# The first-tail patch of four graph layers runs beside the last groups, and the last norms come in three parts

### Which function is being tuned?

```python
def _sage_conv(x, src, dst, Wl, Wr, b, n_nodes):
    msgs = x[src]
    summed = segment_sum(msgs, dst)
    cnt = segment_sum(ones, dst)
    agg = summed / maximum(cnt, 1.0)[:, None]
    return agg @ Wl + x @ Wr + b              # three of these, relu between

h = maximum(_layernorm(x), 0.0);  x = x + sage(sage(sage(h)))
...
copy_sum = segment_sum(feat_n[src], dst)      # the fourth such layer
inner_sum = segment_sum(feat_n[src] * feat_n[dst], dst)
rst = (copy_sum @ w1 + inner_sum @ w2) * rsqrt(in_deg)
h = maximum(_layernorm(x), 0.0)
```

### What does the change do?

In the diff sp, pool, dve, pe and act are SyncE, GpSimd, VectorE, TensorE and ScalarE. The patch has no barrier ahead of it in the four layers. GpSimd gathers the patch rows when the last chunk's totals have landed and scatters when the last stores have; it doesn't wait for a barrier before the next layer's gathers, but for the scatters. TensorE makes the carry after the last group's transposes (with the last two chunks of layers 0 and 1 written out behind the loop). VectorE makes the patch's operands ahead of the last norms, and ScalarE puts the patch's result into a place of its own ahead of them. The last chunk's norms come in three parts of 12, 8 and 8 rows.

```diff
+        LAST_PARTS = ((0, 3 * G4), (3 * G4, 2 * G4), (5 * G4, 2 * G4))
+        NORMS_OF_LAYER = CHUNKS - 1 + len(LAST_PARTS)
+        FIRST_OUT = flat[2][:, 12 * C:12 * C + D]
+        FIRST_RESID = VB[:]
...
-        LAST_PARTS = ((0, 5 * G4), (5 * G4, 2 * G4))
...
             for k, layer in enumerate(LAYERS):
                 layer_program(k, layer)
-                barrier()
                 patched(layer, 1 + (k >= 2))
                 barrier()
...
-                after(layer)
+                if k == 0:
+                    after(layer)
                 gathers(layer, states[k][0:2 * ROWS, :], srcq, lambda i, it, b: pool.wait_ge(s_scan, before[layer, "scan"] - 1 + i))
 
-                after(layer + " patch")
+                if normed:
+                    gather(FIRST_RESID, by_row(resid[k - 2]), at_tail, ROWS - 1, s_patch)
+                pool.wait_ge(s_copied, before[layer, "group"] + GROUPS * (CHUNKS - 1))
+                gather(HH[:, 0, D:D2], states[k][0:2 * ROWS, :], at_tail, ROWS - 1, s_patch)
+                for b in range(2):
+                    pool.wait_ge(s_tot[b], before[layer, "tot"] + 16 * (TURNS + 1))
                 gather(R[:, 0, 0:D], by_row(total[k + 1]), at_tail, ROWS - 1, s_patch)
-                gather(HH[:, 0, D:D2], states[k][0:2 * ROWS, :], at_tail, ROWS - 1, s_patch)
+                for b in range(2):
+                    pool.wait_ge(s_st[b], before[layer, "st"] + 16 * (1 + normed) * TURNS)
                 if normed:
-                    gather(XB[:, 0, 0:D], by_row(resid[k - 2]), at_tail, ROWS - 1, s_patch)
-                    pool.wait_ge(s_done, before[layer, "done"] + CHUNKS + 2)
+                    pool.wait_ge(s_done, before[layer, "done"] + NORMS_OF_LAYER + 1)
...
+                if k < 3:
+                    pool.wait_ge(s_patched, before[layer, "patched"] + 16 * (1 + normed))
...
+                def patch():
+                    dve.wait_ge(s_patch, before[layer, "patch"] + 16 * (2 + normed))
+                    dve.wait_ge(s_carry, before[layer, "carry"] + 1)
+                    step(tt(R[:, 0, 0:D], R[:, 0, 0:D], PS[:, 3, 0:D], ALU.add))
+                    first_operands(k).then_inc(s_ready, 1)
...
                     step.reset()
+                    patch()
                     dve.wait_ge(s_res[1], before[layer, "res"] + 16 * TURNS)
                     dve.wait_ge(s_done, before[layer, "done"] + CHUNKS - 1)
                     for part, (first, n) in enumerate(LAST_PARTS):
...
-                step.reset()
-                barrier()
-
-                dve.wait_ge(s_patch, before[layer, "patch"] + 16 * (2 + normed))
...
+                if not normed:
+                    step.reset()
+                    patch()
...
+                def beside(i, g):
+                    if k >= 2:
+                        early_nodes(i, g)
+                    if isinstance(i, int) and i == CHUNKS - 1 and g == GROUPS - 1:
+                        carry(layer, D, C * D)
...
-                    paired(pe, TURNS, counted)
+                    paired(pe, TURNS - 1, counted)
+                    for i in range(CHUNKS - 2, CHUNKS):
+                        counted(i, i // 2, i % 2)
...
-                barrier()
-                carry(layer, D, C * D)
                 turn(layer, CHUNKS, 0, 0, 1)
                 multiply(layer, CHUNKS, 0, 0, *how, n=1)
...
+                def first_row():
+                    copy(layer, CHUNKS, 0, 0, 1)
+                    multiplied(layer, CHUNKS, 0)
+                    act.activation(FIRST_OUT, PS[:, 6, 0:D], ACT.Relu if k < 2 else ACT.Identity).then_inc(s_out, 1)
...
+                    first_row()
                     normed_last()
...
-                barrier()
-                copy(layer, CHUNKS, 0, 0, 1)
-                put(layer, CHUNKS, 0, 0, 1, free=None)
+                    first_row()
```

More of the change, by code:

```diff
@@ L395, in build_program @@
             plan(layer, ld=TURNS * 16, res=normed * TURNS * 16, st=(1 + normed) * TURNS * 16, tot=TURNS * 16, gath=TURNS * 16 * G4,
-                 scan=CHUNKS, ready=GROUPS * CHUNKS + 1, group=GROUPS * CHUNKS + 1, done=(CHUNKS + 2) * normed, ln=normed, carry=1,
+                 scan=CHUNKS, ready=GROUPS * CHUNKS + 1, group=GROUPS * CHUNKS + 1, done=(CHUNKS + len(LAST_PARTS)) * normed, ln=normed, carry=1,
                  patch=(2 + normed) * 16, patched=(1 + normed) * 16)
@@ L406, in build_program @@
             BAR[name] = len(BAR)
-            BAR[name + " patch"] = len(BAR)
         for name in ("att1", "soft1", "sum1", "sum1 patch", "att2", "soft2", "sum2", "sum2 patch"):
@@ L640, in layer_program @@
                         early_nodes(CHUNKS * (k - 2) + i)
-                    sp.wait_ge(s_done, before[layer, "done"] + CHUNKS + 1)
+                    sp.wait_ge(s_done, before[layer, "done"] + NORMS_OF_LAYER)
                     states_out(CHUNKS - 1, 1)
@@ L911, in _ @@
                 if k < 3:
-                    scatter(O[:, 0, 0:D], states[k + 1], to_tail, ROWS - 1, s_patched)
+                    scatter(FIRST_OUT, states[k + 1], to_tail, ROWS - 1, s_patched)
                 else:
-                    scatter(O[:, 0, 0:D], states[3], to_tail4, 3 * ROWS - 1, s_patched)
+                    scatter(FIRST_OUT, states[3], to_tail4, 3 * ROWS - 1, s_patched)
                 if normed:
-                    scatter(XB[:, 0, 0:D], by_row(resid[k - 1]), to_tail, ROWS - 1, s_patched)
+                    scatter(FIRST_RESID, by_row(resid[k - 1]), to_tail, ROWS - 1, s_patched)
+                if k < 3:
+                    pool.wait_ge(s_patched, before[layer, "patched"] + 16 * (1 + normed))
             after("att1")
@@ L1395, in new_states @@
                 stats_ = RSTATS[:, some]
-                at = RNORMS + (k - 2) * (CHUNKS + 1) + part
+                at = RNORMS + (k - 2) * NORMS_OF_LAYER + part
                 dve.wait_ge(s_out, before[layer, "group"] + AHEAD + GROUPS * i + (first + n) // G4)
@@ L1414, in new_first @@
             def new_first(layer):
-                o, xb = O[:, 0, 0:D], XB[:, 0, 0:D]
+                o, xb = FIRST_OUT, FIRST_RESID
                 step(tt(xb, xb, o, ALU.add))
@@ L1533, in _ @@
                     paired(dve, TURNS, turn)
-                step.reset()
-                barrier()
-                dve.wait_ge(s_patch, before[layer, "patch"] + 16 * (2 + normed))
-                dve.wait_ge(s_carry, before[layer, "carry"] + 1)
-                step(tt(R[:, 0, 0:D], R[:, 0, 0:D], PS[:, 3, 0:D], ALU.add))
-                first_operands(k).then_inc(s_ready, 1)
+                if not normed:
+                    step.reset()
+                    patch()
                 if normed:
@@ L2018, in early_nodes @@
                         node_unit(*units[g])
-                made = products(layer, *how, beside=early_nodes if k >= 2 else None)
+                def beside(i, g):
[3 more added lines that the diff above has]
+                        carry(layer, D, C * D)
+                made = products(layer, *how, beside=beside)
                 def counted(i, it, b):
@@ L2376, in scaled @@
                             last.then_inc(s_rscaled, 1)
-                normed_at = RNORMS + (k - 2) * (CHUNKS + 1)
+                normed_at = RNORMS + (k - 2) * NORMS_OF_LAYER
                 def deviations(count, first, n):
```

### What did one profiled run look like?

How to read it: one execution, slowest core, us unless ns; L and a number is a source line. 1 busy time by engine, 2 the same in 40 slices (tenths; PEclk the granted TensorE clock), 3 DMA queues, 4 the chain that set the end, 5 groups by cost and what they waited for, 6 DMA issues and landing times. The chain is left out here.

```text
span 5787.0 us, 73805 instructions
## 1 busy us (share of the span) xinstructions
PE 3709.5 (64%) x19719; PEld 2514.4 (43%) x19719; DVE 3909.2 (68%) x14049; ACT 2746.9 (47%) x6856; POOL 3902.0 (67%) x4002
## 2 busy tenths in 40 slices
PE   5997888888178878886776555467758756560000
PEld 3554555555155555554554344446546523330000
DVE  8997999999444444444554566566669877787553
ACT  5996677777311111112565576522226677780000
POOL 7777777777677767776775777477730077745777
PEclk9999999999555555565566566577778978885555
DMA  2212444332133333334554445433226768862221
GB/s 55 55 48 84 138 158 160 128 116 97 59 95 102 102 92 108 102 96 129 153 161 154 126 143 157 138 102 97 90 93 250 275 119 136 134 135 110 96 95 50
DMA packets 414875, 685.45 MB, mean 118 GB/s; under 512 B 283647, under 2 KB 290054, under 8 KB 409220
## 3 DMA queue, kind: packets, MB, share of 16 engines
q1 hardware_dynamic: 281038, 550.53, 26.9%
q0 software_dynamic: 129216, 130.96, 13.5%
q10 hardware_dynamic: 4342, 0.79, 0.1%
HBM read 310.94 MB, written 373.78 MB: 118 GB/s over the span
## 5 line engine op out<-in xcount | busy, mean ns | idle before, releaser
L792 POOL DMA_INDIRECT G<-states,srcq x1568 | 1510.5, 963 | 490.1 <-issue 476.9
L2295 ACT COPY AT<-PS 128x512 f32<-128x512 f32 (+1 forms) x494 | 285.3, 583 | 1332.6 <-PE PS L1964 783.6
L1472 DVE SCALAR_TENSOR_TENSOR R<-R,same,G 128x64 f32<-128x64 f32 x1568 | 447.7, 285 | 632.1 <-DMA G<-states,srcq 516.8
L1949 PE MATMUL PS<-ident,HH 128*128 128x128 f32 x1964 | 437.7, 368 | 520.7 <-DVE HH L1379 282.9
L1949 PEld LDWEIGHTS PS<-ident,HH 128*128 128x128 f32 x1964 | 315.7, 193 | 634.3 <-DVE HH L1379 313.2
L1964 PEld LDWEIGHTS PS<-WD,AT 128*128 128x128 f32 x2358 | 476.5, 300 | 170.5 <-issue 170.2
L870 POOL DMA_INDIRECT out_nodes<-O,dstq x392 | 395.4, 1009 | 226.5 <-issue 121.2
L1964 PE MATMUL PS<-WD,AT 128*128 128x64 f32 x2358 | 529.6, 398 | 0.0
L792 POOL DMA_INDIRECT EE<-node_info,srcq x392 | 391.2, 998 | 128.5 <-issue 128.5
L792 POOL DMA_INDIRECT PG<-in_x,rs_dst x392 | 390.4, 996 | 119.5 <-issue 119.5
L792 POOL DMA_INDIRECT PG<-in_x,rs_src x392 | 374.8, 956 | 132.7 <-issue 132.7
(11 more groups left out here) (477 smaller groups left out, 10048.5 us busy)
## 6 DMA issues: line engine op xcount, KB each, us to landing
states<-O SPq DMA_DIRECT2D x70, 896.0 KB, 3.6
HH<-states SPq DMA_DIRECT2D x56, 896.0 KB
total<-R SPq DMA_DIRECT2D x56, 896.0 KB, 3.6
XB<-resid SPq DMA_DIRECT2D x42, 896.0 KB
states<-HH SPq DMA_DIRECT2D x28, 896.0 KB, 3.7
G<-states,srcq POOLq DMA_INDIRECT x1568
resid<-XB SPq DMA_DIRECT2D x28, 896.0 KB, 7.0
xl_of_src<-O SPq DMA_DIRECT2D x14, 1792.0 KB, 6.8
```

Of the source, the lines that this page charges most:

```text
L792: return pool.indirect_dma_start(to, None, table_, bass.IndirectOffsetOnAxis(ap=idx, axis=0)).then_inc(signal, 16)
L1472: row = dve.scalar_tensor_tensor(out=R[:, b, j * D:(j + 1) * D], in0=row_before, scalar=same[:, bass.ds(i * C + j, 1)], in1=G[:, b, j * D: ...
L1949: last = pe.transpose(PS[:, 4 + k, q * P:(q + 1) * P], HH[:, b, (g * G4 + q) * D2:(g * G4 + q + 1) * D2], ident[:])
L2295: act.copy(AT[:, k, 0:n * P], PS[:, 4 + k, 0:n * P]).then_inc(s_copied, 1)
```

### How long did it take before?

| what | value |
|---|---|
| median of 3 runs | 5766.99 us (5753.44 to 5777.74) |
| the profiled execution | 5788.9 us, its span 5787.0 us |
| busy: TensorE, VectorE, ScalarE, GpSimd | 64%, 68%, 47%, 67% |
| mean granted TensorE clock | 0.732 of full |
| layer 0, last chunk to next layer | store issued 2107.01 us, next gather 2120.59 us |
| end of layer 3 | last store issued 3740.39 us, next phase 3760.28 us |
| store of totals (896 KB), median from issue to landing | 3.6 us |

### Did it help?

The kernel needs nearly the same time, 0.48% less.

The changed kernel takes 5732.6 us (median of 20 runs, 5719.98 to 5762.65), the kernel before 5759.96 us (20 runs, 5744.46 to 5786.18). The ratio is 0.9952, with a 95% interval of 0.994 to 0.9964: 27 us less, 0.48%. It is faster, and just inside the bound of 0.5%. The profiled execution, at 5762.65 us (5760.9 us of span), is the slowest of its 20 runs, and that of the kernel before took 5788.9 us; single runs of one kernel differ by more than the change is worth. So what the traces say is read stage by stage, and the sizes of whole runs are taken from the sets of runs and not from single ones.

The account below looks back on a forecast made before the run. It took the kernel to stand in serial seams at the four layers' ends, no engine busy, latency bare. Layers 0 and 1 give 14 us, layers 2 and 3 17: 31 of 5767, so 5736 us, range 5718 to 5755.

Parts of the forecast that it names:

- the bound of 0.5%: Whole kernel: line between outcomes; chances were faster by over 0.5% 0.55, within 0.5% 0.42, slower by over 0.5% 0.03.
- The stretch behind the last store: Ends of the four layers: only scatters and landing stay; 7.2 us removed in layers 0 and 1 each, 10.5 in 2 and 3.
- What is given back in layers 2 and 3: Last norms: VectorE's patch waits for the totals' gather, so the last store comes 1.5 to 2 us later per layer.
- the third part adds a round trip: Last norms, layers 2 and 3: the third part shortens the first, yet adds a VectorE-ScalarE round trip of about 1 us.
- the time from the gather of the totals to VectorE's add that reads it: Patch in layers 2 and 3: 3.9 us from gather to reader, taken from layer 0; the patch ends about 3726.
- writing out TensorE's last chunks costs nothing: Layers 0 and 1: peeled turns on TensorE should cost nothing, since GpSimd's gathers pace those layers.
- The way to a slowdown: Layers 2 and 3: late totals' store, norms slip over 10.5 us, TensorE stalls at loop exits; about 5780 us, chance 0.03.

### Why was the prediction right, and where its terms were off?

**The main cause.** The kernel gained 27 us (ratio 0.9952, interval 0.994 to 0.9964) because the gathers, matmuls and copies that patch one row in each partition, which stood one behind the other after the last store of each of four layers, now run while the last groups and stores do. The number that shows it: from the last store of states to the next phase the traces have 13.58, 13.58, 24.93 and 20.49 us before, and 6.76, 6.76, 13.88 and 10.36 after, 34.8 us less. Putting the old order back in layers 0 and 1 alone brought 13.5 us back, nearly half of the 29.2 us that the four layers gained in the traces.

**The stretch behind the last store: right.** The prediction took 7.2 us for layers 0 and 1 and 10.5 for 2 and 3, 35.4 in all, by leaving only the scatter of the patched row and its landing behind that of the store. Measured: 6.8, 6.8, 11.1 and 10.1, 34.8 in all. What stays is 2.46 us from scatter to next gather in layer 0 and 3.9 us for two scatters in layer 3, where 2.6 and 3.7 were forecast (the 3.7 counted to SyncE's first load, which comes 0.2 us ahead of the gather; so counted 3.7 were measured too). The Trainium skill, in "DMA: Bandwidth & Descriptors", section "Anatomy of one DMA — SWDGE (gpsimd) path", puts the fixed cost of a DMA that GpSimd issues at about 2.0 us, most of it the confirmation that the data landed; by its fit of 2.0 us plus bytes over 436e3, an estimate for the 32 KB of one row in each of 128 partitions is 2.1 us. The trace agrees within 0.4 us, with its 2.46 us. The same page says in "Two DMAs through the same engine are not ordered" that a DMA that reads bytes which an earlier DMA writes can see stale data, and that the ordering a kernel has is the completion semaphore. By that the scatter's landing has to be waited for ahead of the next gather, as this kernel does; no run here leaves the wait out.

**What is given back in layers 2 and 3: the step that was off.** The prediction put the last store of states 1.5 to 2 us later in each, since VectorE waits for the gather of the totals at the patch and the third part adds a round trip. In layer 3 it came 0.4 us sooner (22.81 us after the store of totals instead of 23.24). Two terms were mis-sized. The first is the time from the gather of the totals to VectorE's add that reads it: 3.9 us were taken from the kernel before, where VectorE waited there for a second gather behind the first. In the changed kernel the other gathers go out ahead of it, and it is 2.5 us. So VectorE's wait (5.85 us) was no longer than the one for ScalarE's output that it replaced (5.97 us), and the norms began 0.6 us later than before, where the forecast had the patch end 2.4 us later. All told the patch costs 1.4 us: with it behind the norms the store came after 21.40 us. The second is the third part, which wins more than its round trip. Alone in the kernel before, it brought the store from 23.24 to 21.41 us: the first part's square root ran 2.5 us sooner, and the further round trip took 0.7 us and not the forecast 1. 1.8 won and 1.4 lost leave 0.4.

**Layers 0 and 1: a small term not forecast.** The last store of states comes 0.43 us later after that of the totals (11.70 for 11.27), and with carry and patch behind the barrier again it was 11.28. The forecast that writing out TensorE's last chunks costs nothing held, as they were written out in that run too. TensorE now does the carry (two matmuls, 0.63 us) between the last groups, which is the likely price.

**Layer 2.** The trace of the changed kernel gave back 5.1 us between totals and last states, where 1.5 to 2 were forecast. 4.5 of them were there at the store of the last chunk but one, whose rows the patch doesn't touch, and the lag began at the fifth of the 14 chunks. It goes with the granted TensorE clock, which was 0.55 and 0.54 over that chunk and the one before it (near the lower level, 1.2 GHz), where the trace before has 0.69 and 0.54. A trace of nearly the same program (the patch behind the norms) has 0.59 in both and lacks the lag: 24.0 us and not 31.1. That the clock is the cause was not shown by a run of its own.

**The third part as the source of the gain** was the strongest rival afterwards. With the kernel before and three parts alone the four layers gained 2.3 us in the trace and the ratio was 0.9986 (0.9967 to 1.0005); in the changed kernel with two parts it stayed at 0.9939 (0.9917 to 0.9962). The way to a slowdown that the prediction named, last norms slipping by more than the 10.5 us that their seams gave, didn't come: GpSimd had the totals 4.3 and 4.2 us after their store's issue in layers 2 and 3, not late under the other stores.

**The sum.** 5736 us were forecast, 31 less than before, and a chance of 0.55 was put on more than 0.5%. Measured were 5732.6 us and 0.48%, by the ratio on the other side of that bound by two hundredths of a per cent, which the interval doesn't tell apart. That the sum came so near is in part luck. The time is 3 us below the forecast although 4 us less were gained, as the kernel before has a median of 5759.96 us over 20 runs and not the 5767 of three. And the 3 to 4 us forecast as given back in layers 2 and 3 were not lost as forecast: the traces have 0.4 won in layer 3 and 5.1 lost in layer 2, of which 4.5 are older than the last chunk's norms. What the traces gained in the four layers, 29.2 us, lies within the interval of the ratio, about 21 to 35 us.

### What carries over to other kernels?

Look at the end of each phase for a few small instructions that run one behind the other across engines while nothing else does; ask of each what it really reads. Here only the scatters of the patched row needed the last store to have landed, and 7 to 11 us of the rest fitted beside it, though busy times hardly fell. When such work is put ahead of a critical chain in an engine's order, look at what that engine waits for there: a wait that stands in the place of another costs only the difference and the work behind it, 1.4 us here, and splitting the chain's first step finer can pay it back. When a latency is taken from an old trace, look at what else the reader waited for there. Where runs spread as much as the gain, cut the traces at the same stores and compare stretch by stretch.

### What did the runs show of the hardware?

- The granted TensorE clock rose at another time in six traces whose program in this layer was the same up to there: chunks 3 and 4 of layer 2 had 0.69 and 0.54, 0.55 and 0.68, 0.59 and 0.59, or 0.55 and 0.54, and with the last of these chunk 4's states were stored 3.6 to 4.4 us later than in the kernel before. The stores of the changed kernel stayed 4.2 to 7.1 us late in the rest of the layer. No run here shows what decides it.
- A store that goes out sooner needn't land sooner. In layer 2, where node rows are loaded and stored as well, the last store of states went out 1.8 and 2.0 us sooner than in the kernel before with the three parts alone and with the patch behind the norms, but from there to GpSimd's start it took 11.6 and 12.4 us instead of 10.4 and 10.1 in the kernels before and after, so 0.6 us of it were left with the three parts alone and none with the patch behind the norms. In layer 3 it took 6.1 to 6.5 us in all.
- GpSimd started 4.30 us after the issue of the last store of states in layers 0 and 1 where it waited for the landing itself, and 3.85 us where SyncE waited and a barrier released it, in the kernel before and with the old seam put back. This 0.45 us is in every trace; its cause is open.
